# Turned causal weights copied in runs, and read by the weighing of values with a stride of eight floats

## The edit

The turned weights are laid out as `[key, step in tile, octet, key tile, (query, head)]` in place of `[key, octet, key tile, (block, head), query]`. The copies keep the order in which the transposes leave the columns in PSUM, in every batch. In batches 2 and 3 one copy takes both octets; in batches 0 and 1 there are still two. The reordering moves into the read of the weighing: the queries of one head are eight floats apart, so its moving operand, in every batch, is read with a stride of 32 bytes. Before, its elements stood in runs of 64 contiguous queries. The second octet's semaphore is waited on in batches 0 and 1 alone. The copy of `attnT` no longer reorders.

```diff
-        probsT = sb("probsT", [P, OCT, T, 2 * HO, P // 2])
+        probsT = sb("probsT", [P, SPT, OCT, T, P])
...
-        def copy_pT(eng, copy, o, done, b, n):
-
-            eng.wait_ge(pT_ps.sem, pT_ps.at(b, OCT * n + o + 1))
+        def copy_pT(eng, copy, o, octets, done, b, n):
+
+            eng.wait_ge(pT_ps.sem, pT_ps.at(b, OCT * n + o + octets))
             t, c = n // SPT, n // SPT + 1
             if n % SPT == 0 and b * T + t >= 1:
                 eng.wait_ge(av_ps.sem, av_ps.at(b, t))
-            copy(probsT[:, o, 0:c, :, (n % SPT) * QB:(n % SPT + 1) * QB].rearrange("p c (z h) i -> p (c z) h i", z=2),
-                 ps[:, turned_bank(b, n, o), 0:c * P].rearrange("p (k i h) -> p k h i", i=QB, h=HO)
-                 ).then_inc(done.sem, 1)
+            bank = turned_bank(b, n, o)
+            copy(probsT[:, n % SPT, o:o + octets, 0:c, :].rearrange("p o c r -> p o (c r)"),
+                 ps[:, bank:bank + octets, 0:c * P]).then_inc(done.sem, 1)
...
-                    copy_pT(act, copy, 0, pT_first, b, n)
-                    copy_pT(act, copy, 1, pT_second, b, n)
+                    if b < 2:
+                        copy_pT(act, copy, 0, 1, pT_first, b, n)
+                        copy_pT(act, copy, 1, 1, pT_second, b, n)
+                    else:
+                        copy_pT(act, copy, 0, OCT, pT_first, b, n)
...
-                copy(attnT[:, t * P:(t + 1) * P].rearrange("p (n z i) -> p z n i", z=2, i=QB),
-                     ps[:, AM, 0:P].rearrange("p (z n i) -> p z n i", z=2, i=QB)
-                     ).then_inc(attnT_ready.sem, 1)
+                copy(attnT[:, t * P:(t + 1) * P], ps[:, AM, 0:P]).then_inc(attnT_ready.sem, 1)
...
             def weigh_values(b, t):
                 pe.wait_ge(pT_first.sem, pT_first.at(b, (t + 1) * SPT))
-                pe.wait_ge(pT_second.sem, pT_second.at(b, (t + 1) * SPT))
+                if b < 2:
+                    pe.wait_ge(pT_second.sem, pT_second.at(b, (t + 1) * SPT))
...
-                                      v_two[:, b % 2, c, h, :], probsT[:, h // HO, c, h % HO::HO, :],
+                                      v_two[:, b % 2, c, h, :],
+                                      probsT[:, :, h // HO, c, :].rearrange("p n (z i h) -> p h n z i", i=QB, h=HO)[:, h % HO],
                                       start=(c == 0), stop=(c == t))
```

More of the change, by code:

```diff
@@ L295, in build_sandwich @@
         rel_rows = sb("rel_rows", [P, NREL])
-        space = probsT[:].rearrange("p o t r i -> p (o t r i)")
+        space = probsT[:].rearrange("p n o t r -> p (n o t r)")
         def part(n):
@@ L1612, in scores @@
                     pe.wait_ge(pT_first.sem, pT_first.at(b, n - 1))
-                    pe.wait_ge(pT_second.sem, pT_second.at(b, n - 1))
                 L = QS * (n + 1)
@@ L1774, in quat @@
                 pe.wait_ge(b7_free, fill_no["F", b, 35] + 1)
+                if b == 0:
+                    pe.wait_ge(pT_second.sem, pT_second.at(2, 0))
                 if b >= 1:
@@ L1778, in quat @@
                     pe.wait_ge(pT_first.sem, pT_first.at(B, 0))
-                    pe.wait_ge(pT_second.sem, pT_second.at(B, 0))
                 for i in range(NCH + 5):
```

## The program it belongs to

```python
scores = jnp.einsum('bhid,bhjd->bhij', q, k)
rel = jnp.einsum('bhid,pd->bhip', q, rel_key)
rel_idx = jnp.clip(j - i + p - 1, 0, p - 1)
bias = jnp.take_along_axis(rel, jnp.broadcast_to(rel_idx[None, None], (b, h, s, s)), axis=3)
logits = jnp.where(causal[None, None], (scores + bias) * scale, -jnp.inf)
attn = jax.nn.softmax(logits, axis=-1)
out = jnp.einsum('bhij,bhjd->bhid', attn, v)
```

## Baseline

| what | value |
|---|---|
| time, median of 3 runs (lowest to highest) | 840.39 us (834.44 to 840.51) |
| the profiled execution's own time | 837.61 us |
| its span | 835.4 us |
| TensorE matmul busy | 716.0 us (86%), 7633 instructions |
| ScalarE busy | 487.1 us (58%), 1075 instructions |
| VectorE busy | 415.1 us (50%) |
| GpSimd busy | 178.0 us (21%) |
| stretch 130 to 250 us: TensorE / ScalarE busy | 104.88 / 74.38 us |
| stretch 250 to 370 us: TensorE / ScalarE busy | 110.14 / 84.39 us |
| stretch 370 to 490 us: TensorE / ScalarE busy | 112.63 / 87.91 us |

### Profiler output for the unedited kernel

One profiled execution on the slowest core, in us unless ns is written; L12 is line 12 of the kernel. 1 busy time (PEld: TensorE's weight loads), 2 busy tenths in 40 slices (PEclk: granted clock), 3 DMA queues, 4 the chain that ended last, 5 costly groups with the idle time before them and its releaser, 6 DMA issues. The chain is left out here.

```text
span 835.4 us, 20029 instructions
## 1 busy us (share of the span) xinstructions
PE 716.0 (86%) x7633; PEld 491.6 (59%) x7633; DVE 415.1 (50%) x1391; ACT 487.1 (58%) x1075; POOL 178.0 (21%) x307
## 2 busy tenths in 40 slices
PE   5779998989789999888999987888886878689994
PEld 3567775656545656565566653465653655467763
DVE  3355536483253464226364655564946746531336
ACT  3455575576567686866768745468454546555331
POOL 7101020000100000010100014323324484226130
PEclk9899998999899999999999997989988999989998
DMA  4610410000600100511101312000521121101010
GB/s 117 211 15 5 156 8 5 5 2 16 181 7 14 18 2 15 155 31 17 18 2 52 102 31 70 23 22 25 157 67 39 48 68 29 42 26 49 20 38 26
DMA packets 72354, 40.36 MB, mean 48 GB/s; under 512 B 42726, under 2 KB 62140, under 8 KB 72132
## 3 DMA queue, kind: packets, MB, share of 16 engines
q1 hardware_dynamic: 70468, 35.81, 15.7%
q0 software_dynamic: 1536, 3.15, 1.3%
q10 hardware_dynamic: 256, 0.13, 0.1%
HBM read 20.98 MB, written 17.96 MB: 47 GB/s over the span
## 5 line engine op out<-in xcount | busy, mean ns | idle before, releaser
L967 ACT ACTIVATE late<-ps 128x512 f32<-128x512 f32 x256 | 150.8, 604 | 134.6 <-PE ps L1788 132.9
L1240 DVE TENSOR_REDUCE neg_max<-ps 128x2 f32<-128x32 f32 (+31 forms) x128 | 90.4, 707 | 158.9 <-PE ps L1632 155.4
L1788 PE MATMUL ps<-q_heads,k_parts 128*128 128x512 f32 x256 | 131.4, 532 | 16.9 <-ACT late L967 12.6
L807 ACT ACTIVATE probsT<-ps 128x128 f32<-128x128 f32 (+3 forms) x271 | 103.2, 430 | 72.2 <-PE ps L1647 49.3
L893 ACT ACTIVATE probs<-ps,neg_max 128x16 f32<-128x16 f32 (+31 forms) x256 | 110.1, 492 | 11.9 <-DVE neg_max L1240 11.2
L1647 PE MATMUL ps<-ident,probs 128*128 128x128 f32 x640 | 97.4, 283 | 8.3 <-ACT probs L893 8.0
L671 POOL TENSOR_TENSOR q_wide<-qT,eighth_mask 128x1024 f32<-128x1024 f32 x16 | 31.3, 1953 | 285.7 <-PE ps L1632 159.5
L1647 PEld LDWEIGHTS ps<-ident,probs 128*128 128x128 f32 x640 | 76.2, 144 | 25.3 <-ACT probs L893 13.6
L1788 PEld LDWEIGHTS ps<-q_heads,k_parts 128*128 128x128 f32 x256 | 48.2, 196 | 67.2 <-ACT late L967 42.6
L1803 PE MATMUL ps<-late,v_two 128*9 128x512 f32 x512 | 70.2, 621 | 9.6 <-DVE late L1226 7.9
L1625 PE MATMUL ps<-kT_two,q_wide 64*64 64x262 f32 (+16 forms) x1024 | 73.1, 351 | 3.7 <-DMA q_rel<-q_by_token 1.8
(11 more groups left out here) (274 smaller groups left out, 1138.2 us busy)
## 6 DMA issues: line engine op xcount, KB each, us to landing
k_parts<-k_half SPq DMA_DIRECT2D x16, 256.0 KB, 3.3
q_parts<-q_half SPq DMA_DIRECT2D x16, 256.0 KB, 4.0
k_parts<-k_parts SPq DMA_DIRECT2D x16, 256.0 KB, 3.1
q_heads<-q_parts SPq DMA_DIRECT2D x64, 64.0 KB, 2.0
x_by_expert<-q_heads SPq DMA_DIRECT2D x3, 960.0 KB, 5.8
probsT<-x_by_expert SPq DMA_DIRECT2D x45, 64.0 KB, 1.9
y_by_expert<-probsT SPq DMA_DIRECT2D x45, 64.0 KB, 1.5
q_rel<-q_by_token SPq DMA_DIRECT2D x128, 8.0 KB, 2.4
```

Source lines behind the costliest of these rows:

```text
L807: return nc.scalar.activation(o, i, ACT.Copy)
L967: nc.scalar.activation(head_probs[:, i % SLOTS, :], ps[:, banks[i % len(banks)], :], ACT.Exp).then_inc(e2_ready.sem, 1)
L1240: nc.vector.tensor_reduce(neg_max[:, n % 4, :], ps[:, k:k + OCT, 0:QS * (n + 1)], axis=AXX, op=ALU.max, negate=True).then_inc(max_ready.se ...
L1788: mm(ps[:, banks[i % R], :], k_parts[:, hg, kc * P:(kc + 1) * P], q_heads[:, hg % 2, g, :], start=True, stop=True).then_inc(s2_ready.sem, 1)
```

## Expected

The prediction took TensorE to bound the kernel where the change acts, busy 327.65 of 360 us. It summed 840.4 + 40 (weighing) - 3 (engines catching up) - 2 (shorter copy waits) to about 876 us, range 862 to 900.

## Timing with the edit

The edit cost 4.6% of the run time.

The changed kernel took 875.09 us (median of 4 runs, 872.81 to 878.45), beside 838.0 us for the kernel before (median of 4 runs, 834.44 to 840.51): a ratio of 1.0459, 95% interval 1.0415 to 1.0503. It is 37 us slower.

The account below looks back on a forecast made before the run.

Parts of the forecast that it names:

- That the weighing would double: Weighing's 1280 matmuls, 40.3 us, read at 32 bytes: last tile from 3.68 to 7.4 us, four batches gain 40 us.
- That all of it would lie on the path: TensorE bounds the kernel and works in order, with nothing else to do during the weighing, so its added 40 us count.
- 3 us back: ScalarE and VectorE catch up during the longer weighing, sparing some later waits: 3 us taken off.
- 6 us less work on ScalarE: Batches 2 and 3: 64 pairs of copies become 64 single ones, saving 0.1 us a pair, 6 us in all.
- 1 to 3 us back on TensorE: TensorE regains 1 to 3 us of its 5.3 us wait for copies ahead of the scores; 2 us in the sum.
- The total: Whole kernel: 840.4 + 40 - 3 - 2, about 876 us; chance 0.90 of being slower by over 1%.
- The two credits of 5 us together: The 3 us for ScalarE and VectorE catching up and the 2 us for TensorE's shorter waits for copies.
- The case named for no loss: Weighing's four column groups each tolerate the stride at a quarter of the array: nothing added, 838 us; no separate chance given.
- The opposite case: Weighing's four strided streams hinder each other, costing more than double and stretching the range upward; no separate chance given.

## Review

### Why the prediction was right, and which of its terms were off

The main cause is the stride in the read of the weighing. With only that read changed, to a stride of eight floats in the old layout with the old copies, the kernel took 873.06 us beside 836.04 us, and the weighing's TensorE time went from 40.3 to 77.4 us. With everything of the change but the stride, it took 838.33 us.

- **That the weighing would double, as line 1536 had shown.** Right. The projection at line 1536 reads its moving operand at 32 bytes from element to element, and eight of its instructions took 2.11 us where eight contiguous ones of the same shape took 1.06 us, a factor of 1.99. The weighing of the last tile (128 instructions) went from 3.68 to 7.62 us, a factor of 2.07; over the kernel the factor is 77.4 / 40.3 = 1.92. It is lower because two of the sixteen weighings of the kernel before ran wholly or in part at a granted clock of 0.50 and took 1.90 and 4.98 us, where others of the same size took 1.06 and 3.68 us at full clock; the same two in the changed kernel took 2.04 and 7.62 us, as at full clock. The term was 40 us and measured 37.1 us; those 2.1 us are most of the difference.
- **That all of it would lie on the path.** Right. TensorE was already the bound: with the stride alone its busy time rose by 34.7 us in the profiled executions (716.0 to 750.7), its idle time stood still (119.4 and 120.1 us), and the medians differ by 37.0 us.
- **3 us back, because ScalarE and VectorE would catch up while the weighing runs.** Wrong. TensorE's idle time did not fall: 119.4 us before, 120.1 us with the stride alone, 122.9 us after the whole change. At the last tile the trace shows why: what the two engines need next is made by TensorE after the weighing, so VectorE's wait there rose from 2.13 to 6.05 us and ScalarE's from 3.44 to 7.38 us. Over the kernel VectorE's wait for the weighing rose by 36.9 us.
- **6 us less work on ScalarE, and of it 1 to 3 us back on TensorE, from the single copies.** Wrong. ScalarE's busy time fell by 1.3 us (487.1 to 485.8). TensorE's largest wait for the copies, the 5.3 us that the gain was to come from, stayed at 5.4 us; a smaller one fell by 1.1 us (1.7 to 0.6), and its wait for ScalarE ahead of the quaternion scores rose by 0.6 us (12.6 to 13.2). With the single copies and the new layout but no stride the kernel was not faster: ratio 1.0024, interval 0.9997 to 1.0051. The reason that the forecast gave for a small gain, that the single copy waits for both octets' transposes, was in fact one for no gain: in the step looked at, the later start costs 0.17 us, more than the 0.06 us by which one copy is shorter than two overlapping ones.
- **The total.** 876 us was forecast (the terms add up to 875.4), 875.09 us came. The two credits of 5 us together that did not come are offset by the weighing's term being 3 us smaller than counted and by the kernel before running at 838.0 us beside the changed one in place of 840.4. The direction and the mechanism were read off; a hit to a microsecond is errors that cancel, and so luck.
- **The case named for no loss**, that four narrow column groups side by side would bear the stride that a full-width matmul does not, did not come true. The opposite case, that the four strided streams would hinder each other well beyond a doubling, did not either: the factor is 2.07 at full clock, close to the 1.99 of a single stream.

### What to carry to other kernels

When a reordering can sit in a copy of ScalarE or in the moving operand of a matmul, put it in the copy: here ScalarE's 128x512 copy took 599 ns with the reordering and 596 ns without, while the matmuls' time nearly doubled. Before moving a stride into a matmul, look in the trace for one of the same shape that already reads with a stride: eight instructions at 2.11 us beside eight at 1.06 us gave this result ahead of any run. Joining two copies that already overlap saved 0.06 us of length here and delayed the start by 0.17 us.

### What the runs showed of the hardware that was not expected

The step of the cost. For the float32 moving operand of 128 columns a distance of 8 bytes cost 2.0 us of 40.3, one of 16 bytes cost 36.1 us, and one of 32 bytes 37.1 us. Gathering from eight chunks of the layout, in runs of 16 floats, cost nothing (39.9 us).

The clock. The weighing of a batch's first tile is 32 instructions. In two traces that of batch 1 ran wholly at a granted clock of 0.50 (1.2 GHz), and that of batch 3 at 1.00 (2.4 GHz). With the contiguous read (kernel before):

```profile
137.14:139.04 1.90, 1.90 (x32) 0.50 0.12 7
386.34:387.40 1.06, 1.06 (x32) 1.00 0.58 124
```

and with the stride of eight floats alone:

```profile
147.41:149.45 2.04, 2.03 (x32) 0.50 0.07 4
412.69:414.73 2.04, 2.04 (x32) 1.00 0.46 94
```

The strided read takes 2.04 us at either clock; the contiguous one needs 0.84 us more at the lower. So the stride cost 0.98 us of 1.06 at the full clock and 0.14 us of 1.90 at the lower one: whoever had measured it at the lower clock would have found it nearly free. The weighing of batch 1's last tile fits this: strided it took 7.62 us at a mean granted clock of 0.82, as at 1.00, and contiguous 4.98 us at 0.73 beside 3.68 us at 1.00. That is one tile of each kind and not an experiment of its own.

The side of ScalarE. The copy's form lines of the kernel before (reading PSUM at eight floats, writing in runs of eight):

```profile
L807 ACT ACTIVATE probsT<-ps 128x512 f32<-128x512 f32 x64 | 34.9, 599 | 15.6 <-PE ps L1647 15.6
```

and of the changed kernel (everything contiguous in a bank; 16 of the 48 are single copies of 256 columns from each of two banks):

```profile
L807 ACT ACTIVATE probsT<-ps 128x512 f32<-128x512 f32 x48 | 27.1, 596 | 20.9 <-PE ps L1647 20.9
```

The difference of 3 ns of 599 is no larger than that of a copy which the change leaves alone (L967, now L968: 604 and 601 ns). So the stride of 32 bytes in PSUM that ScalarE read with before cost it nothing that can be seen here, while the same stride in SBUF costs TensorE a factor of 1.92. What ScalarE would pay for such a stride when it reads SBUF, no run here shows.
